# A recurrent layer's round in another order, with the token mix's additions on VectorE

**Trace summary.** One profiled execution on the slowest core, in us unless ns is written; L12 is line 12 of the kernel. 1 busy time (PEld: TensorE's weight loads), 2 busy tenths in 40 slices (PEclk: granted clock), 3 DMA queues, 4 the chain that ended last, 5 costly groups with the idle time before them and its releaser, 6 DMA issues. The chain is left out here.

```text
span 3893.0 us, 61177 instructions
## 1 busy us (share of the span) xinstructions
PE 3368.2 (87%) x19456; PEld 2411.7 (62%) x19456; DVE 2453.6 (63%) x4614; ACT 1180.6 (30%) x3342; POOL 1349.3 (35%) x1383
## 2 busy tenths in 40 slices
PE   5889888988988898898889658888888879999999
PEld 3555555555555555555555336666666669999998
DVE  3778787787878778777877635555555543333333
ACT  1122212212221221222122136666666632222221
POOL 1544354344435434443543214444444400000000
PEclk8789988988998998898899779999999989999999
DMA  3000000000000000000000121111111011000000
GB/s 120 1 12 17 18 1 18 17 1 18 17 18 1 17 18 1 17 18 17 1 12 11 54 104 40 44 44 38 44 44 44 23 59 37 32 32 32 32 32 33
DMA packets 70520, 111.05 MB, mean 29 GB/s; under 512 B 13376, under 2 KB 22336, under 8 KB 70304
## 3 DMA queue, kind: packets, MB, share of 16 engines
q1 hardware_dynamic: 70304, 108.40, 8.3%
HBM read 83.22 MB, written 25.17 MB: 28 GB/s over the span
## 5 line engine op out<-in xcount | busy, mean ns | idle before, releaser
L595 POOL TENSOR_TENSOR st<-st,r_ 128x512 f32<-128x512 f32 x512 | 690.0, 1349 | 1200.6 <-DVE st L584 1200.6
L584 DVE TENSOR_TENSOR_SCAN st<-w_,kv 128x512 f32<-128x512 f32 x512 | 710.8, 1388 | 132.1 <-DVE kv L575 118.6
L396 PE MATMUL bank<-x,W 128*128 128x256 f32 x2048 | 535.4, 409 | 56.9 <-POOL x L390 54.3
L396 PEld LDWEIGHTS bank<-x,W 128*128 128x128 f32 x2048 | 393.1, 201 | 167.5 <-issue 97.0
L1278 POOL TENSOR_SCALAR sc<-sc,rden 128x256 f32<-128x256 f32 x512 | 253.2, 507 | 447.3 <-DVE rden L1251 447.3
L575 DVE TENSOR_TENSOR kv<-bank,k_ 128x510 f32<-128x510 f32 x512 | 344.7, 673 | 96.5 <-PE bank L516 79.4
L516 PE MATMUL bank<-vhi,toall 32*128 32x256 f32 x1024 | 319.5, 343 | 56.4 <-DVE kv L575 55.3
L516 PEld LDWEIGHTS bank<-vhi,toall 32*128 32x128 f32 x1024 | 189.3, 192 | 275.3 <-DVE kv L575 121.9
L1618 DVE CAST glh<-gl 128x256 fp32r<-128x256 f32 x256 | 76.6, 299 | 413.1 <-ACT gl L1608 413.1
L1232 DVE CUSTOM_DVE_ANT_0 sc<-bank,mneg 128x256 f32<-128x256 f32 x512 | 195.4, 419 | 204.8 <-PE bank L1189 190.3
L1261 ACT ACTIVATE sc<-sc,nmx 128x256 f32<-128x256 f32 x512 | 255.4, 501 | 135.9 <-DVE nmx L1242 131.6
(11 more groups left out here) (176 smaller groups left out, 6831.6 us busy)
## 6 DMA issues: line engine op xcount, KB each, us to landing
W<-in_w_b SPq DMA_DIRECT2D x12, 1024.0 KB, 9.2
x_t<-in_x SPq DMA_DIRECT2D x16, 512.0 KB, 3.7
x<-in_x SPq DMA_DIRECT2D x16, 512.0 KB, 3.9
scratch<-xk SPq DMA_DIRECT2D x16, 512.0 KB, 2.9
h_in<-scratch SPq DMA_DIRECT2D x16, 512.0 KB, 3.5
cx<-in_ctxt SPq DMA_DIRECT2D x16, 512.0 KB, 3.8
hb<-scratch SPq DMA_DIRECT2D x16, 512.0 KB, 3.6
scratch<-hb SPq DMA_DIRECT2D x16, 512.0 KB, 2.8
```

The lines of the kernel that those rows point to most:

```text
L396: last = pe.matmul(bank[:, half * T:(half + 1) * T], W[:, wt, i, c * 128:(c + 1) * 128], x5[:, g, i, :], start=(i == 0), stop=(i == EC - 1))
L584: dve.tensor_tensor_scan(st[:, n % NRING].rearrange("p c t -> p (c t)"), w_[:, par, two, :].rearrange("p c t -> p (c t)"), kv[:, n % NKV]. ...
L595: pool.tensor_tensor(st[:, n % NRING], st[:, n % NRING], r_[:, par, 2 * cp:2 * cp + 2, :], ALU.mult).then_inc(S_POOL.sem, 1)
```

**Old kernel.**

- median of 3 runs: 3902.0 us (3901.99 to 3902.63)
- profiled execution: its time, its span: 3894.83 us, 3893.0 us
- mean granted TensorE clock: 0.92
- busy: TensorE, VectorE, ScalarE, GpSimd: 3368.2, 2453.6, 1180.6, 1349.3 us
- `st` times r on GpSimd (L595), 512 instructions: 690.0 us, 1349 ns each
- scans (L584), 512 instructions: 710.8 us, 1388 ns each
- additions of the mix on GpSimd (L390), 160 instructions: 216.0 us, 1372 ns each
- products `kv` (L575), 512 instructions: 344.7 us, 673 ns each

**Computes.**

```python
xn  = ln(x);  sx = shift(xn) - xn
xxx = tanh((xn + sx*maa_x) @ maa_w1).reshape(b, l, 5, 1, 32) @ maa_w2
x5  = xn + sx*(maa_stack + xxx)                       # five mixes
w   = exp(-exp(time_decay + tanh(x5[1] @ decay_w1) @ decay_w2))
k, v, r, g = x5[0] @ Wk.T, x5[2] @ Wv.T, x5[3] @ Wr.T, silu(x5[4] @ Wg.T)
def step(s, (r_t, k_t, v_t, w_t)):                    # over the 256 tokens
    a = k_t[:, :, :, None] * v_t[:, :, None, :]
    return a + w_t[..., None]*s,  einsum('bhk,bhkd->bhd', r_t, u*a + s)
att = groupnorm(scan(step, s0)) * gn_w + gn_b
x   = x + (att * g) @ Wo.T
x   = x + sigmoid(xr @ ffn_Wr.T) * (square(relu(xk @ ffn_Wk.T)) @ ffn_Wv.T)
```

**Change tried.** The additions `x5 += xn` move from GpSimd to VectorE, with a semaphore of their own, right behind the products that they follow. VectorE issues the product of element n+1 ahead of the scan of element n. A group's sum is taken six elements behind rather than five, ScalarE reads it two elements later, and `rb` and `zv` move to element 4. Most of the tail (the last projections, the last group, the norm, `X_xx`, `X_hid`) goes into the slots of the next round; there are no slots of number -1 any more, and `LAG` is 1.

```diff
-        LAG = 2
+        LAG = 1
         SLOTS = {
-            -1: [("G", 0, 0, 0), ("N_out", -1)], 0: [("G", 0, 0, 1)], 1: [("N_affine", -1), ("G", 0, 1, 0), ("N_gate", -1)],
...
+            0: [("P_zk", 0, 3), ("S_end", -1), ("X_xx", 1)], 1: [("P_vr", 0, 3, 0), ("N", -1), ("N_out", -1)],
+            2: [("P_vr", 0, 3, 1), ("P_low", 0, 3)], 3: [("N_affine", -1), ("X_hid", 1), ("N_gate", -1)],
+            4: [("X_mix", 1, 0), ("G", 0, 0, 0)], 5: [("G", 0, 0, 1), ("G_out", 0, 0)], 6: [("wo", -1, 0, 0)],
+            7: [("X_mix", 1, 1), ("wo", -1, 0, 1)], 8: [("G", 0, 1, 0)], 9: [("G", 0, 1, 1), ("G_out", 0, 1)],
...
+            12: [("P_zk", 1, 0), ("k_norm", -1)], 13: [("X_mix", 1, 3), ("P_zk", 1, 1)], 14: [("P_zk", 1, 2)],
...
+            30: [("P_vr", 1, 2, 1), ("P_low", 1, 2)], 31: [("fv", -1, 1, 0), ("fv", -1, 1, 1)],
         }
-        TAIL = [("P_zk", 1, 3), ("X_xx", 2), ("P_vr", 1, 3, 0), ("S_end", 0), ("P_vr", 1, 3, 1), ("N", 0), ("S_begin", 1),
-                ("X_hid", 2), ("save", -1)]
+        TAIL = [("S_begin", 1), ("save", -1)]
```

```diff
         def x_dve2(dve, b, m):
...
+            for g in gs:
+                for h in (at,) if len(gs) == 2 else (0, 1):
+                    dve.wait_ge(X_DVE.sem, X_DVE.count(b, f"mix{g}{2 * h + 1}"))
+                    dve.tensor_tensor(x5[:, g, 2 * h:2 * h + 2, :], x5[:, g, 2 * h:2 * h + 2, :],
+                                      xn[:, 2 * h:2 * h + 2, 1:T + 1], ALU.add).then_inc(X5_DVE.sem, 1)
...
-        def x_pool2(pool, b, m):
...
+        def s_dve(dve, b, par, n):
+            two = slice(2 * elements[n][1], 2 * elements[n][1] + 2)
+            if n == 0:
+                s_dve_kv(dve, b, par, 0)
+            if n + 1 < NE:
+                s_dve_kv(dve, b, par, n + 1)
             dve.wait_ge(S_DVE.sem, S_DVE.count(b, f"kv{n}"))
...
-            if n == 1:
+            if n == ZV_AT:
                 dve.wait_ge(S_PE.sem, S_PE.count(b, "rb"))
...
-        BEHIND = 5
+        BEHIND = 6
+        RB_AT, ZV_AT = 4, 4
...
-            g = group_at(n)
+            g = group_at(n - 2)
             return g // 2 if g is not None and g % 2 else None
```

More of the change, by code:

```diff
@@ L171, in build @@
                       + [f"mix{g}{c}" for g, h in mixed for c in (2 * h, 2 * h + 1)])
-        X_POOL = steps("X_POOL", ["eps", "rstd"] + [f"x5{g}{halves[h]}" for g, h in mixed])
-        P_PE = steps("P_PE", ["dh"] + [f"{n}{c}" for c in cs for n in ("zk", "vr")])
-        P_ACT = steps("P_ACT", ["dh"] + [f"{n}{c}" for c in cs for n in ("ez", "w", "k", "v", "vhi", "r")])
+        X_POOL = steps("X_POOL", ["eps", "rstd"])
+        X5_DVE = steps("X5_DVE", [f"x5{g}{halves[h]}" for g, h in mixed])
+        P_ORDER = ["zk0", "zk1", "zk2", "vr0", "vr1", "vr2", "zk3", "vr3"]
+        P_PE = steps("P_PE", ["dh"] + P_ORDER)
+        P_ACT = steps("P_ACT", ["dh"] + [n + p[2] for p in P_ORDER for n in (("ez", "w", "k") if p[0] == "z" else ("v", "vhi", "r"))])
         P_DVE = steps("P_DVE", [f"{n}{c}" for c in cs for n in ("vlo", "ru")])
@@ L195, in build @@
         S_PE = steps("S_PE", ["v0", "v1"] + [name for n in range(NE) for name in
-                                             ([f"v{n + 2}"] if n + 2 < NE else []) + (["rb"] if n == 0 else [])
-                                             + ([f"o{group_at(n)}"] if group_at(n) is not None else [])] + [f"o{NE // GROUP - 1}"])
-        S_DVE = steps("S_DVE", [name for n in range(NE) for name in [f"kv{n}", f"scan{n}"] + (["zv"] if n == 1 else [])])
+                                             ([f"v{n + 2}"] if n + 2 < NE else []) + (["rb"] if n == RB_AT else [])])
+        SO_PE = steps("SO_PE", [f"o{g}" for g in range(NE // GROUP)])
+        S_DVE = steps("S_DVE", ["kv0"] + [name for n in range(NE) for name in ([f"kv{n + 1}"] if n + 1 < NE else []) + [f"scan{n}"]
+                                          + (["zv"] if n == ZV_AT else [])])
         S_POOL = steps("S_POOL", [f"rs{n}" for n in range(NE)])
[L200 to L203, removed]
+        S_ACT = steps("S_ACT", [f"i{n}" for n in range(NE)])
+        SA_ACT = steps("SA_ACT", [f"{n}{i}" for i in cs for n in ("att", "sq")])
         N_PE = steps("N_PE", ["var"])
@@ L303, in x_act1 @@
             if later(b):
-                act.wait_ge(X_POOL.sem, X_POOL.count(b - 1, f"x5{NG - 1}b"))
+                act.wait_ge(X5_DVE.sem, X5_DVE.count(b - 1, f"x5{NG - 1}b"))
             for c in cs:
@@ L341, in x_dve_shift @@
             if later(b):
-                dve.wait_ge(X_POOL.sem, X_POOL.count(b - 1, f"x5{NG - 1}b"))
+                dve.wait_ge(X5_DVE.sem, X5_DVE.count(b - 1, f"x5{NG - 1}b"))
             dve.tensor_copy(xn[:, :, 0], pr1[:, :]).then_inc(X_DVE.sem, 1)
@@ L401, in p_pe @@
             if c == 0:
-                pe.wait_ge(X_POOL.sem, X_POOL.count(b, f"x5{GW}b"))
+                pe.wait_ge(X5_DVE.sem, X5_DVE.count(b, f"x5{GW}b"))
                 if later(b):
@@ L416, in p_pe_vr @@
                 if c == 0:
-                    pe.wait_ge(X_POOL.sem, X_POOL.count(b, f"x5{GR}b"))
+                    pe.wait_ge(X5_DVE.sem, X5_DVE.count(b, f"x5{GR}b"))
                 project(pe, PB[1], 1, WR, GR, c).then_inc(P_PE.sem, 1)
@@ L422, in p_pe_vr @@
             else:
-                pe.wait_ge(X_POOL.sem, X_POOL.count(b, f"x5{GV}b"))
+                pe.wait_ge(X5_DVE.sem, X5_DVE.count(b, f"x5{GV}b"))
                 if later(b):
@@ L457, in p_act_vr, with p_dve @@
             act.activation(r_[:, par, c, :], PB[1][:, T:2 * T], ACT.Copy).then_inc(P_ACT.sem, 1)
-        def p_dve(dve, b, par, c, u):
-            if u == 0:
-                return
+        def p_dve(dve, b, par, c):
             dve.wait_ge(P_ACT.sem, P_ACT.count(b, f"vhi{c}"))
@@ L469, in p_dve @@
             if later(b):
-                dve.wait_ge(S_PE.sem, S_PE.count(b - 1, f"o{2 * c}"))
+                dve.wait_ge(SO_PE.sem, SO_PE.count(b - 1, f"o{2 * c}"))
             dve.scalar_tensor_tensor(zv[:, c, :], r_[:, par, c, :], vcol("bonus", c), k_[:, par, c, :], ALU.mult, ALU.mult)\
@@ L480, in g_pe @@
             if h == 0:
-                pe.wait_ge(X_POOL.sem, X_POOL.count(b, f"x5{GG}b"))
+                pe.wait_ge(X5_DVE.sem, X5_DVE.count(b, f"x5{GG}b"))
             project(pe, PB[h], 0, WG, GG, 2 * h)
@@ L512, in s_values @@
                 pe.wait_ge(S_DVE.sem, S_DVE.count(b - 1, f"kv{NE - 2 + n}"))
+            if n % 8 == 0:
+                pe.wait_ge(P_DVE.sem, P_DVE.count(b, f"vlo{i}"))
             rows = slice(32 * j, 32 * (j + 1))
@@ L526, in s_group @@
                 if i:
-                    pe.wait_ge(S_ACT.sem, S_ACT.count(b, f"sq{i - 1}"))
+                    pe.wait_ge(SA_ACT.sem, SA_ACT.count(b, f"sq{i - 1}"))
                 pe.matmul(AB[:, 0:T], idn[:, :], zv[:, i, :], start=True, stop=False)
@@ L533, in s_group @@
                                      start=False, stop=(cp == 1 and m == 1))
-            last.then_inc(S_PE.sem, 1)
+            last.then_inc(SO_PE.sem, 1)
         def s_pe_begin(pe, b, par):
-            pe.wait_ge(P_DVE.sem, P_DVE.count(b, f"vlo{EC - 1}"))
             s_values(pe, b, 0)
@@ L543, in s_pe @@
                 s_values(pe, b, n + 2)
-            if n == 0:
+            if n == RB_AT:
                 if later(b):
-                    pe.wait_ge(S_ACT.sem, S_ACT.count(b - 1, f"sq{EC - 1}"))
+                    pe.wait_ge(SA_ACT.sem, SA_ACT.count(b - 1, f"sq{EC - 1}"))
                 pe.wait_ge(P_DVE.sem, P_DVE.count(b, f"ru{EC - 1}"))
@@ L562, in s_dve_centre, with s_dve_kv @@
                                      ALU.mult, ALU.add).then_inc(S0_DVE.sem, 1)
-        def s_dve(dve, b, par, n):
+        def s_dve_kv(dve, b, par, n):
             i, cp, j = elements[n]
             two = slice(2 * cp, 2 * cp + 2)
-            if n == 0:
-                dve.wait_ge(P_ACT.sem, P_ACT.count(b, f"r{EC - 1}"))
+            if n in (0, GROUP):
+                dve.wait_ge(P_ACT.sem, P_ACT.count(b, f"k{2 * cp + 1}"))
             dve.wait_ge(S_PE.sem, S_PE.count(b, f"v{n}"))
@@ L579, in s_dve @@
             if n >= NRING:
-                dve.wait_ge(S_PE.sem, S_PE.count(b, f"o{(n - NRING) // GROUP}"))
+                dve.wait_ge(SO_PE.sem, SO_PE.count(b, f"o{(n - NRING) // GROUP}"))
             elif later(b):
-                dve.wait_ge(S_PE.sem, S_PE.count(b - 1, f"o{(NE - NRING + n) // GROUP}"))
+                dve.wait_ge(SO_PE.sem, SO_PE.count(b - 1, f"o{(NE - NRING + n) // GROUP}"))
             alone(dve, passed)
@@ L586, in s_dve @@
                .then_inc(S_DVE.sem, 1)
-            if n == 1:
+            if n == ZV_AT:
                 dve.wait_ge(S_PE.sem, S_PE.count(b, "rb"))
+                dve.wait_ge(P_ACT.sem, P_ACT.count(b, f"r{EC - 1}"))
                 dve.tensor_tensor(zv[:, :, :], AB[:, T:2 * T].unsqueeze(1).broadcast_to([128, EC, T]), v_[:, :, :], ALU.mult)\
@@ L593, in s_pool @@
             cp = elements[n][1]
+            if n in (0, GROUP):
+                pool.wait_ge(P_ACT.sem, P_ACT.count(b, f"r{2 * cp + 1}"))
```

(50 more changed lines are left out.)

**Forecast.** It took TensorE as the nearer bound, 114.6 us of a 131.2 us round, with VectorE close behind. Saving 6 us in each of 16 rounds, 96 us, gave about 3805 us, with 8 chances in 10 between 3700 and 3895.

**After the run.** Faster: a run takes 6.0% less time than it did.

The changed kernel takes 3666.7 us (median of 4 runs, 3664.74 to 3670.8) against 3902.32 us for the kernel before, measured beside it: a ratio of 0.9396, 95% interval 0.938 to 0.9413.

What follows compares the result with a forecast made beforehand.

Steps and rivals of the forecast that it cites:

- TensorE as the nearer bound: Rounds of 131.2 us: TensorE busy 114.6 us, VectorE 104.1 us, leaving 16.6 us of TensorE's waits.
- A little over a third: TensorE's waits: of 16.6 us a round, 6 us would go, 96 us over 16 rounds.
- that ceiling: TensorE and VectorE: in-order lists that release each other don't get both engines over 95% busy; losing all waits would save 266 us.
- The change leaves TensorE's work as it is: TensorE: its work would stay unchanged, with a busy time of 114.6 us a round.
- The product ahead as 7.4 us a round: VectorE: the scan's wait for the product just issued goes, 118.6 us over 16 rounds, paying for the additions.
- VectorE's price: Ten additions of 128x512 a round on VectorE, about 0.62 us each, 6.2 us a round, bringing it to about 110 us.
- bounded nothing: GpSimd: losing its 216 us of additions would not matter, as it idles most of the round.
- The way to the slower side: Additions delay products TensorE's next values need, lengthening every round by 6.2 us: about 4000 us; slower had chance 0.14.
- The stop where two rounds meet: Between rounds: most of the stop without scans goes, GpSimd idling 14.98 us there; TensorE gains less than the stop.

**Why the prediction was wrong.**

It had the direction and the engine that bounds, and too small a gain: 97 us (3805 us, with 3700 to 3895 as the range) against 236 (3666.7 us).

The main cause of the outcome is the new order together with the product issued ahead of the scan. The order alone, with the additions on GpSimd and each product right before its own scan, took 3796 us, 108 us less than before. With the product ahead in that order it took 3668 us, another 128 us less. With the additions on VectorE as well, the whole change, it is 3667 us. Neither part does it by itself: the product ahead in the old order took 3984 us. Between the first and the last scan, the change took 161.8 us from TensorE's idle time and 50.7 us from its busy time.

**TensorE as the nearer bound, 16.6 us of waits a round.** Right. Between the first and the last scan TensorE had 257.5 us without work before and 95.7 us after, 16.1 and 6.0 us a round.

**"A little over a third" of these waits go, 6 us a round, 96 us in all.** This is the term that failed first: 63% went, 161.8 of 257.5 us. The argument for a small share was that two in-order lists that release each other don't both get over 95% busy. After the change TensorE is at 94.9% (1787.39 of 1883.10 us) and VectorE at 91.2%: that ceiling was not passed, but nothing in it led to a third. The profile before allowed a better estimate: it listed TensorE's waits one by one, and five of the six longest were for other work than the product (54.3 us for the additions, 46.8 for the second norm, 35.7 and 29.8 for `xk`, 11.3 for `x`, 178 us together). After the change none of these five is left. The order alone would not have kept the gain: with it alone TensorE's wait for the products grew from 55.3 to 161.7 us, and only with the product ahead as well did it come down to 85.5.

**"The change leaves TensorE's work as it is."** True of the matmuls, not of their time, and this was the second term, put at nothing: TensorE's busy time fell by 50.7 us, about 3 us a round, while its mean granted clock rose from 0.90 to 0.95, so that it was at 1.2 GHz for about a tenth of the stretch instead of a fifth. It shows in groups whose waits went; the product of `xk` and the output product (of `att`) in the kernel before, and the same in the kernel after (busy us, mean ns of one, then the idle time ahead of them):

```profile
L698 PE MATMUL bank<-xk,W 128*128 128x256 f32 x512 | 157.5, 462 | 35.2 <-DVE xk L791 34.0 <-ACT xl L741 0.7
L673 PE MATMUL bank<-W,att 128*128 128x512 f32 x256 | 156.8, 745 | 19.2 <-DVE x L757 12.1 <-DVE att L662 7.0
```

```profile
L705 PE MATMUL bank<-xk,W 128*128 128x256 f32 x512 | 131.3, 401 | 4.9 <-DVE xk L798 4.1 <-ACT xl L748 0.7
L680 PE MATMUL bank<-W,att 128*128 128x512 f32 x256 | 127.9, 624 | 7.8 <-DVE att L669 7.0 <-DVE x L764 0.8
```

Not every group gained: the projections took 535.4 us before and 549.6 us after. What the clock did can be counted by laying its records over those of the matmuls. In the stretch from the first to the last scan, TensorE had matmuls under way at 1.2 GHz for 332.9 us before and for 166.5 us after, and for 394.5 us in the changed kernel with the product put back right before its scan. Between the last two, half of the difference is 114.0 us, and the busy time differs by 113.8 us: so the lower clock accounts for it, as if a matmul took twice as long there. From the kernel before to the changed one, half of the difference is 83 us, of which 50.7 us show; the 47 more matmuls in the stretch are a part of what went the other way, the rest is open. The mean clock alone doesn't tell: at 0.90, TensorE was busy for 1838 us in the kernel before and for 1901 us with the product put back.

That waits made the clock fall was not tried by itself and stays inferred. In the kernels of this study, a clock of 0.95 went with 96 to 100 us of TensorE's idle time, 0.92 to 0.93 with 151 to 169, 0.90 with 192 and 258, 0.89 with 286 and 0.88 with 329. The Trainium skill, "TensorE: Matmul & The Clock Gate", section "HAM oscillation — how this bites in real kernels", describes a matmul loop whose waits (there for DMA) drop the clock, so that the next burst of matmuls starts at the lower one. The runs agree with that in direction.

**The product ahead as 7.4 us a round "which pays for the additions".** Wrong in kind: the 118.6 us that VectorE idled behind its products were counted, but what the product ahead shortens is TensorE's waiting. TensorE may spread the next values into a bank only when the product has read it, so an earlier product also releases TensorE earlier. With the whole change but the product put back right before its scan, the kernel took 3884 us, 217 us more: TensorE waited 184.7 us for products instead of 85.5, and was busy for 114 us more with the clock at 0.90. VectorE's own waits behind the products were 126 us.

**The additions.** VectorE's price was a little low: 678 ns each against the 620 ns estimated.

```profile
L378 DVE TENSOR_TENSOR x<-x,xn x160: 671/678/687, 30.6 to 1824.3; 128x512 f32<-128x512 f32 x160
```

That GpSimd's additions "bounded nothing" was wrong for the order before, where TensorE waited 54.3 us for them (moved to VectorE there, it still waited 48.4 us), and right in the new order: put back on GpSimd there, with the rest as changed, they left the time at 3668 us. VectorE's price did not show there either. Part of it came back in the scans, which took 1428 ns in the mean with the additions on VectorE and 1522 ns with them on GpSimd, 48 us over all 512.

**The way to the slower side.** It was real and was outweighed. In the old order the additions on VectorE cost 31 us (3935 us), and in the new order without the product ahead 88 us (3884 against 3796 us). The mechanism was the one that the prediction named: TensorE's wait for the products rose by 23 us in either order, from 55.3 to 78.4 and from 161.7 to 184.7 us. Nor does the product ahead help by itself: alone in the old order it made the kernel 81 us slower (3984 us). VectorE then has to wait for the values of the next element before it may scan this one, and in the old order those stand in TensorE's list behind slot work that itself waits for VectorE. VectorE's waits for values rose there from 75.1 to 363.0 us.

**The stop where two rounds meet.** It was listed as a gain, and it is: with the last projections, the last group's sum and the norm's sum put back into the tail of the changed kernel the time was 3736 us, so taking them out of the tail is worth about 69 us with the other parts in place. In the whole change GpSimd's pause there shrank from 14.98 to 9.38 us. How the rest of the order's gain divides among the other slots, the lag, the wider spacing and the finer waits (TensorE waits for the values of one value dimension rather than of all four) was not tried.

**What to carry to other kernels.**

Read a reorder from the list of waits of the bounding engine, kind by kind, and ask of each whether its producer can stand further ahead, and which wait takes its place; a flat share of the idle time undersized this one by 66 us. Issuing the product that frees a buffer ahead of a long operation paid here only in the order in which the values for the next product were ready early enough: the same edit changed the time by -128 us in one order and +81 us in the other, where VectorE then waited 363 us for them. And where the granted clock is below 1.0, waits removed from TensorE may give back matmul time too, here 51 us beside 162 us of waits.

**What the runs showed of the hardware.**

VectorE and GpSimd slow each other when they run together, and the one that starts second pays. In the changed kernel a scan with GpSimd idle took 1.21 us, and one that began while GpSimd multiplied took 1.93 us (timeline: start, length, engine, line):

```profile
1114.17 1.21 DVE L588 TENSOR_TENSOR_SCAN st<-w_,kv 128x512 f32<-128x512 f32 x1
...
1115.46 1.27 POOL L602 TENSOR_TENSOR st<-st,r_ 128x512 f32<-128x512 f32 x1 [5.26 <-DVE st L588]
...
1115.88 1.93 DVE L588 TENSOR_TENSOR_SCAN st<-w_,kv 128x512 f32<-128x512 f32 x1
```

The scan began 0.42 us into the multiplication of 1.27 us and took 0.72 us longer, close to the 0.85 us that they overlapped. Over all scans of that kernel, the 285 that met no GpSimd instruction took 1.21 us in the mean, and the 209 that began during one took 1.74 us. The other way round, a multiplication that began 0.16 us into a scan took 2.10 us, and the scan no longer than alone:

```profile
1148.58 1.20 DVE L588 TENSOR_TENSOR_SCAN st<-w_,kv 128x512 f32<-128x512 f32 x1
1148.74 2.10 POOL L602 TENSOR_TENSOR st<-st,r_ 128x512 f32<-128x512 f32 x1 [3.70 <-DVE st L588]
```

The Trainium skill, "SBUF — State Buffer", section "Who interferes with whom", states that a VectorE instruction with two inputs from SBUF (the on-chip memory that both engines read) contends with a GpSimd instruction that reads SBUF; the trace agrees, as the scan reads `w_` and `kv` and the multiplication `st` and `r_` there. In the new order the product ahead raised the mean of the scans, from 1357 to 1428 ns with the additions on VectorE and from 1413 to 1522 ns with them on GpSimd; in the old order it fell from 1388 to 1365 ns. What this costs in time was not tried.
